# Attention and mixture of experts on one core: routed rows written to two rows per token and summed later, half of the shared experts moved behind the routed tiles, three experts split in the mixing stage

## The chip, the cores and the metric

One core of a Trainium2 chip. The metric is the device time of one execution in microseconds. The kernel before took 1180.41 us (median of three runs, 1176.11 to 1182.92).

## What is computed

Activations are 16 batches of 256 tokens of 512 values, 4096 tokens in all. A layer norm and a cross attention come first: scores are summed over the batches before the absolute value, the attention output is normalised, gated by a relu of the tokens times a matrix, projected and added to x with a factor tanh(g). A second layer norm and a mixture of experts follow. The part that the change touches most:

```
logits = x @ gate_w.T                      # 8 experts, two are chosen per token
g_sh = x @ shared_gate.T
u_sh = x @ shared_up.T
out = jax.nn.silu(g_sh) * u_sh @ shared_down.T      # 704 wide
g = jnp.einsum('nh,eih->nei', x, expert_gate)       # 352 wide, per expert
u = jnp.einsum('nh,eih->nei', x, expert_up)
y = jnp.einsum('nei,ehi->neh', jax.nn.silu(g) * u, expert_down)
out = out + jnp.einsum('neh,ne->nh', y, combine)
x = x + jnp.tanh(g_ffn[0]) * out
```

## The kernel before, in words

All matmuls work on float32 values that are split into a high and a low half, so that each product is two or three matmuls. Weights of all experts have to be split once; the halves are kept in DRAM scratch and loaded from there. Each engine runs its own program; the order of the work on each engine and on each DMA queue is written out by hand, with semaphores between them. There are three stages with a barrier in between.

**Scores** (`scores_stage`, L139 to L494) goes through the 16 batches and sums the scores. Beside it POOL splits the shared experts' weights and those of experts 2 and 3 (`split_weights`, L512).

**Mixing** (`mix_stage`, L529 to L916) has one step per batch, software-pipelined over three batches: attention output (`attend`, L850), its norm, the gate (three POOL operations, L836 to L842), the transposition (L884), the projection (L903), the second norm (DVE's `norm`, L725, whose last operation is the 128x1 product of L733), and the transposed, split tokens xt for the experts, stored to DRAM with the tokens themselves. `step` of each engine is called in a loop by `batches` (L593). SP also loads the halves of the shared weights in quarters into the ring, the large SBUF tensor, in steps 0 to 3 (L625), ahead of the step's own loads. POOL subtracts the high from the whole of the context rows two steps ahead (`c_low_part`, L826), after ACT's high half (L655), which waits for the load of c_in (L635).

**Experts** (`ffn_stage`, L919 to L1562) has two parts. First the shared experts: 16 batches of 6 units, 96 units (NS). A unit is an up-projection (`up_shared`, L1450) into PSUM, silu on ACT, a product on DVE, the split by ACT (L1124) and DVE (L1316), and a down-projection (`down_shared`, L1462), two units behind. After a batch DVE adds the result times the gate to the row x1 (`acc_of`, L1327) and SP stores it to the output. In between run the routing arithmetic on DVE (the dictionary `routing`, spread over units 1 to 12), and on POOL the table: 64 indirect writes (`put`, L1401) put the token's number and weight into the slot of its expert, and the table is read back (L1407). Experts 0, 1 and 4 to 7 are split here too, a chunk every second unit: `chunk_high_of` on ACT, `chunk_low_of` on DVE, stores to DRAM.

Then 71 routed tiles (NJ) of 128 slots, sorted by expert. Per tile: POOL gathers the token rows (`fetch`, L1417), PE turns them (`turn_x`, L1477), ACT and DVE split them (L1168, L1361), `up_routed` (L1524), silu and product, `turn_h` (L1498), a split, `down_routed` (L1539), the scaling by ACT (`y_of`, L1176), and POOL adds the rows to the output in DRAM with an accumulating indirect DMA (`scatter`, L1427). POOL's queue holds fetch i and scatter i-6 in turn. Two tiles may add to the same token, so each scatter waits until the one before has landed:

```
            def scatter(j, k):
                pool.wait_ge(y_ready, j + 1)
                wait_alone(pool, scattered[1 - k], 16 * ((j + 1) // 2), passed)
                pool.indirect_dma_start(io["out_rows"], bass.IndirectOffsetOnAxis(ap=slots[:, j, 0:1], axis=0),
                                        y_out(j), None, compute_op=ALU.add).then_inc(scattered[k], 16)
```

PE's loop over the tiles is up(j+1), turn_x(j+2), turn_h(j), down(j-1). The weights lie in four buffers of the ring; SP loads expert x, in 7 pieces with a wait after each (L1084 to L1100), when the tiles of expert x-4 are done.

Of the kernel before, what the change touches and what calls it, by code (L numbers as in the profile page):

```python
# [28 lines left out]
P = 128  # L29
# [51 lines left out]
PIECES = 7  # L81
# [57 lines left out]
def scores_stage(nc, io, keep):  # L139
    ctx = ExitStack()  # L140
    with ctx:
# [51 lines left out]
        a_ready, a_high, upper_set = sem("a_ready"), sem("a_high"), sem("upper_set")  # L193
        gates_loaded, wht_loaded, warmed, s_abs = sem("gates_loaded"), sem("wht_loaded"), sem("warmed"), sem("s_abs")
        a_split, mix_loaded, mix_high = sem("a_split"), sem("mix_loaded"), sem("mix_high")
        pool_chain, tanh_done, passed = sem("pool_chain"), sem("tanh_done"), sem("passed")
# [38 lines left out]
        def _(act):  # L235
            act.wait_ge(eps_set, 1)

            act.activation(warm[:, :], eps[:, :], ACT.Sqrt).then_inc(warmed, 1)
# [61 lines left out]
            act.activation(gates[:, 2:4], gates[:, 0:2], ACT.Tanh).then_inc(tanh_done, 1)  # L300
# [107 lines left out]
        def _(pool):  # L408
# [8 lines left out]
            pool.memset(at_hi[:, :, 1, 0:P].bitcast(F32), 1.0).then_inc(upper_set, 1)  # L417
            pool.memset(at_lo[:, :, 1, 0:P].bitcast(F32), 0.0).then_inc(upper_set, 1)
# [110 lines left out]
def mix_stage(nc, io, keep):  # L529
    ctx = ExitStack()  # L530
    with ctx:
# [22 lines left out]
        wo_hi, wo_lo = high.take([KC, DIM]), high.take([KC, DIM])  # L554
        wr = sb("wr", [P, KC, E], F32)
# [31 lines left out]
        passed = sem("passed2")  # L587
# [5 lines left out]
        def batches(e, step):  # L593
            for b in range(4):
                step(b, b % 2)
            with e.Fori(0, (B - 6) // 2) as i:
                step(2 * i + 4, 0)
                step(2 * i + 5, 1)
            for b in range(B - 2, B + 2):
                step(b, b % 2)  # L600

        @block.sync
        def _(sp):
# [5 lines left out]
            sp.dma_start(keep["slots"][:, :, :], io["blank"]).then_inc(consts_in, 16)  # L609
            for q in range(2):  # L610
                sp.wait_ge(keep["gate_store"][q], 16 * B)
# [9 lines left out]

            def step(b, k):
                if isinstance(b, int) and b < 4:

                    sp.dma_start(keep["ring"][:, b * quarter:(b + 1) * quarter].bitcast(F32),  # L625
                                 io["shared_whole"][:, b * quarter:(b + 1) * quarter]).then_inc(keep["shared_loaded"][b], 16)
# [20 lines left out]
        def _(act):  # L647
# [33 lines left out]

            u_high_part(0)

            def step(b, k):
# [11 lines left out]
                if is_between(b, 0, B - 1):  # L696
                    u_high_part(b + 1)
                if is_between(b - 2, 0, B):
# [12 lines left out]
                if is_between(b, 0, B - 2):  # L711
                    c_high_part(b + 2, k)
                if is_between(b - 1, 0, B):
                    norm_x(b - 1, 0)
# [108 lines left out]
        def _(pool):  # L823
# [5 lines left out]
            pool.wait_ge(consts_in, 112)  # L829

            def step(b, k):
                if is_between(b, 0, B):
                    for q in range(2):
# [8 lines left out]
                        pool.tensor_tensor(z[:, k, q, :], nrm[:, q, :], w_in[:, k, q, :], ALU.mult).then_inc(z_ready, 1)  # L842
                if is_between(b, 0, B - 2):
                    c_low_part(b + 2, k)

# [3 lines left out]
        def _(pe):  # L849
# [18 lines left out]
            def step(b, k):  # L868
# [37 lines left out]
                if isinstance(b, int) and b == 2:  # L906
                    pe.wait_ge(consts_in, 112)
# [11 lines left out]
def ffn_stage(nc, io, keep):  # L919
    ctx = ExitStack()  # L920
    with ctx:
# [20 lines left out]
        acc = sb("acc", [P, 2, DIM], F32)  # L942
        halves = sb("halves", [P, 2, 2 * INT], F32R)
# [14 lines left out]
        put_rec = sb("put_rec", [P, 2, 2, 2, 2], I32)  # L958
# [3 lines left out]
        blank_row = pair[:, 3, :]  # L962

# [15 lines left out]
        h_pad, passed = sem("h_pad"), sem("passed3")  # L979
        pool_zero, pad_store = sem("pool_zero"), sem("pad_store")  # L980
        chain, exp_in, exp_out, top_ready = sem("chain3"), sem("exp_in"), sem("exp_out"), sem("top_ready")
        rank_made, slots_ready, experts_ready = sem("rank_made"), sem("slots_ready"), sem("experts_ready")
        table_clear, staged, table_loaded = sem("table_clear"), sem("staged"), sem("table_loaded")
# [735 lines left out]
```

## Time and profile before

| | us |
|---|---|
| median of three runs | 1180.41 |
| the profiled execution, its own time | 1184.38 |
| its span, first to last instruction | 1182.4 |
| PE busy (matmul) | 1061.8 |
| DVE, ACT, POOL busy | 601.9, 496.4, 574.3 |
| mean granted clock of TensorE | 0.943 of full speed |

Times in rows are in us from the start of the span. PE is TensorE's matmuls and PEld its weight loads, which run beside them; DVE is VectorE, ACT ScalarE, POOL GpSimd, SP the queue that issues most transfers. Busy time says what an engine did, not what it was waited for. Some durations on PE are modelled, so the distance between two starts is a better measure of pace than a duration.

### The profile page before, as it was taken

How to read it: one execution, taken by the hardware profiler on the slowest of the kernel's cores; microseconds unless marked ns; L12 is line 12 of the kernel's file. 1: busy time of each engine (PE TensorE's matmuls, PEld its weight loads, DVE VectorE, ACT ScalarE, POOL GpSimd, SP SyncE). 2: the span in 40 equal slices, each digit the busy share in tenths (PEclk: the TensorE clock that was granted, in tenths of full speed). 3: DMA queues.
4: the chain of work that ended last, by engine and by line, in shares of the span. 5: the costliest groups of instructions: out<-in, count | busy, mean ns of one | idle time of the engine just before them, and what ended most of it. 6: DMA issues, size and time to landing. Idle time of an engine off the chain costs nothing. (4 is left out here: it accounts for less than half of the span.)

```text
span 1182.4 us, 21222 instructions
## 1 busy us (share of the span) xinstructions
PE 1061.8 (90%) x6586; PEld 954.7 (81%) x6586; DVE 601.9 (51%) x1170; ACT 496.4 (42%) x953; POOL 574.3 (49%) x531
## 2 busy tenths in 40 slices
PE   5999997799999999699999999899988988988980
PEld 4999887788898988688999999788877777877770
DVE  6756755577777677476555555333223223322220
ACT  3433455445555655244444444334333333333330
POOL 7889861756557564017773001144444444444442
PEclk7999999788899898799999999999999999999995
DMA  9998865686656664636699998588888877555543
GB/s 360 327 312 299 288 229 195 268 301 226 235 191 219 213 229 163 241 96 195 193 325 319 315 327 274 163 199 209 199 198 188 197 158 176 98 89 90 92 72 44
DMA packets 102508, 251.58 MB, mean 213 GB/s; under 512 B 13184, under 2 KB 21888, under 8 KB 101664
## 3 DMA queue, kind: packets, MB, share of 16 engines
q1 hardware_dynamic: 65760, 160.93, 40.0%
q0 software_dynamic: 24704, 63.93, 24.5%
q10 hardware_dynamic: 11968, 25.69, 5.8%
q8 instruction: 49, 0.80, 0.3%
q14 instruction: 27, 0.22, 0.1%
HBM read 146.30 MB, written 104.21 MB: 212 GB/s over the span
## 5 line engine op out<-in xcount | busy, mean ns | idle before, releaser
L1524 PE MATMUL mm_ps<-ring,xt 128*128 x1136 | 197.0, 326 | 3.6 <-issue 2.2
L1524 PEld LDWEIGHTS mm_ps<-ring,xt 128*128 128x128 f32 x1136 | 188.1, 190 | 11.9 <-issue 6.3
L1450 PEld LDWEIGHTS mm_ps<-xt,ring 128*128 128x128 f32 x1408 | 179.6, 191 | 17.0 <-issue 9.2
L1450 PE MATMUL mm_ps<-xt,ring 128*128 128x256 f32 x1408 | 181.7, 282 | 8.8 <-DMA xt<-xt_s 8.2
L1351 DVE SCALAR_TENSOR_TENSOR h<-silu,mm_ps 128x352 f32<-128x352 f32 x71 | 37.0, 521 | 244.4 <-ACT silu L1158 244.4
L1539 PE MATMUL mm_ps<-ring,ht_split 128*128 (+1 forms) x426 | 119.6, 417 | 9.6 <-issue 7.7
L1427 POOL DMA_INDIRECT out_dram<-pair,slots x36 | 57.3, 1591 | 115.5 <-issue 104.2
L1539 PEld LDWEIGHTS mm_ps<-ring,ht_split 128*128 128x128 f32 (+1 forms) x426 | 77.2, 191 | 36.3 <-issue 24.4
L1427 POOL DMA_INDIRECT out_dram<-route,slots x35 | 55.6, 1589 | 104.6 <-issue 87.1
L903 PE MATMUL y_ps<-ring 128*128 128x512 f32 x384 | 96.6, 409 | 7.7 <-DVE ring L780 7.7
L1462 PE MATMUL mm_ps<-ring,a_split 128*128 128x512 f32 x352 | 97.5, 396 | 3.3 <-DVE a_split L1316 3.3
L451 PE MATMUL w_ps<-ring 128*128 128x512 f32 x384 | 97.2, 402 | 2.4 <-ACT w_out L260 2.2
L903 PEld LDWEIGHTS y_ps<-ring 128*128 128x128 f32 x384 | 74.5, 198 | 26.4 <-DVE ring L780 10.9
L836 POOL TENSOR_TENSOR w_out<-w_out,affine 128x512 f32<-128x512 f32 x32 | 41.2, 1289 | 111.7 <-ACT w_out L669 111.7
L1158 ACT ACTIVATE silu<-mm_ps 128x352 f32<-128x352 f32 x71 | 33.0, 464 | 141.7 <-PE mm_ps L1524 141.7
L1417 POOL DMA_INDIRECT pair<-xn_s,slots x36 | 35.8, 994 | 113.5 <-issue 96.9
L451 PEld LDWEIGHTS w_ps<-ring 128*128 128x128 f32 x384 | 71.0, 192 | 17.3 <-ACT w_out L260 2.7
L1401 POOL DMA_INDIRECT table_s<-put_rec,put_at x64 | 67.3, 1051 | 27.5 <-issue 14.3
L1462 PEld LDWEIGHTS mm_ps<-ring,a_split 128*128 128x128 f32 x352 | 59.6, 189 | 10.5 <-DVE a_split L1316 3.7
L1361 DVE SCALAR_TENSOR_TENSOR xt<-xt,x_ps 128x512 fp32r<-128x512 f32 x71 | 48.8, 687 | 37.4 <-ACT xt L1168 35.6
L861 PE MATMUL u_ps<-ring 128*128 128x256 f32 x384 | 58.0, 315 | 5.1 <-issue 3.6
L861 PEld LDWEIGHTS u_ps<-ring 128*128 128x128 f32 x384 | 55.4, 223 | 5.9 <-issue 5.9
(183 smaller groups left out, 1915.9 us busy)
## 6 DMA issues: line engine op xcount, KB each, us to landing
ring<-expert_s SPq DMA_DIRECT2D x36, 640.0 KB, 5.7
x_in<-x_dram SPq DMA_DIRECT2D x32, 512.0 KB, 6.0
xt_s<-xt_split SPq DMA_DIRECT2D x32, 512.0 KB, 2.6
xt<-xt_s SPq DMA_DIRECT2D x32, 512.0 KB, 5.9
ring<-shared_s SPq DMA_DIRECT2D x4, 2112.0 KB, 10.3
pair<-gu_dram SPq DMA_DIRECT2D x24, 352.0 KB, 5.0
ct_in<-ctx_t_dram SPq DMA_DIRECT2D x16, 512.0 KB, 6.6
c_in<-ctx_dram SPq DMA_DIRECT2D x16, 512.0 KB, 6.6
```

The lines of the kernel that those rows point to most:

```text
L451: mm = pe.matmul(w_ps[:, :], a[:, k, q, c, :], w[:, c, :], start=(c == 0 and n == 0), stop=(c == KC - 1 and n == 2))
L836: pool.tensor_tensor(nrm[:, q, :], nrm[:, q, :], affine[:, 0, :], ALU.mult).then_inc(pool_chain, 1)
L861: mm = pe.matmul(u_ps[:, i, (h % 2) * S:(h % 2 + 1) * S], c[:, k, kt, h * HD:(h + 1) * HD], a[:, h, kt, :], start=(n == 0), stop=(n == 5))
L903: mm = pe.matmul(y_ps[:, q, :], a[:, q, c, :], w[:, c, :], start=(c == 0 and n == 0), stop=(c == KC - 1 and n == 2))
L1351: dve.scalar_tensor_tensor(out=h[:, k, 0:INT], in0=silu[:, k, :], scalar=SPLIT, in1=gu_routed(k, 1), op0=ALU.mult, op1=ALU.mult).then_inc( ...
L1361: dve.scalar_tensor_tensor(out=xt[:, k, 0, 1, :], in0=xt[:, k, 0, 0, :].bitcast(F32), scalar=1.0 - SPLIT, in1=x_ps[:, :], op0=ALU.mult, op ...
L1401: pool.indirect_dma_start(io["table_cells"], bass.IndirectOffsetOnAxis(ap=put_at[:, k, r, q:q + 1], axis=0), put_rec[:, k, r, q, :], None) ...
L1427: pool.indirect_dma_start(io["out_rows"], bass.IndirectOffsetOnAxis(ap=slots[:, j, 0:1], axis=0), y_out(j), None, compute_op=ALU.add).then ...
L1450: mm = pe.matmul(gu_shared(k, side), ring[:, at:at + P], xt[:, b % 2, :, p, c * P:(c + 1) * P], start=(c == 0 and p == 0), stop=(c == KC - ...
L1462: mm = pe.matmul(y_shared(b, q), a_split[:, n % 4, p, q * P:(q + 1) * P], ring[:, at:at + DIM], start=(r == 0 and p == 0), stop=(r == SR))
L1524: mm = pe.matmul(gu_routed(k, side), xt[:, k, 0, p, c * P:(c + 1) * P], ring[:, bass.ds(r * EXW + at, INT)], start=(c == 0 and p == 0), st ...
L1539: mm = pe.matmul(y_routed(k), ht[0:rows, k, p, c * P:(c + 1) * P], ring[0:rows, bass.ds(r * EXW + part_start(p, KC + c), DIM)], start=(c = ...
```

## The change

- A routed row is no longer added to the output. The table has a third entry, the destination: token's first choice goes to row t of a scratch tensor y_s, its second to row 4096 + t, and empty slots to spare rows. The write is a plain indirect DMA with four semaphores, and no write waits for the one before.
- Shared experts: batches 0 to 7 (NE = 48 units) run ahead of the routed tiles as before, but are stored to a scratch tensor acc_s. Batches 8 to 15 run behind the routed tiles. While they do, POOL sums for each batch two rows of y_s and, for an early batch, acc_s, for a late one x1; DVE adds the late shared result to that. SP loads the parts in five rotating sets, and stores the output.
- The halves of the shared weights stay in the ring, so the routed experts have two buffers, each loaded in 4 pieces when the expert before last is done.
- Experts 4, 5 and 6 are split in the mixing stage: 21 chunks in its first 14 steps, the high half on ACT, the low half on POOL, load and store on SP. The halves lie in the end of the ring, so the shared weights are loaded in steps 4 to 6 and, the last quarter, in step 16. The loops over the steps are written out.
- In the shared units, the routing arithmetic runs in units 0 to 8. Blank rows and their two stores are gone.

```diff
-PIECES = 7
+PIECES = 4
+TA = 8
+LATE = B - TA
+SETS = 5
...
         def batches(e, step):
-            for b in range(4):
+            for b in range(B + 2):
                 step(b, b % 2)
-            with e.Fori(0, (B - 6) // 2) as i:
...
+        def chunks_in(b, late):
+            if not 0 <= b < 2 * MIXED // 3:
+                return []
+            first = 3 * (b // 2)
+            if b % 2 == 0:
+                return [first] if late else []
+            return [first + 2] if late else [first + 1]
...
# SP, mixing
             def step(b, k):
-                if isinstance(b, int) and b < 4:
-                    sp.dma_start(keep["ring"][:, b * quarter:(b + 1) * quarter].bitcast(F32),
...
+                if 4 <= b < 7:
+                    load_shared(b - 4)
+                if b == B:
+                    for i in range(2):
+                        sp.wait_ge(split_store[i], 16 * len(range(i, MIXED, 2)))
+                    load_shared(3)
...
+                for m in chunks_in(b - 1, False) + chunks_in(b - 1, True):
+                    store_split(m)
+                    if m + 2 < MIXED:
+                        load_raw(m + 2)
...
# POOL, mixing
+                for m in chunks_in(b, False):
+                    chunk_low_of(m)
                 if is_between(b, 0, B - 2):
                     c_low_part(b + 2, k)
+                for m in chunks_in(b, True):
+                    chunk_low_of(m)
...
         RS = SR + 1
-        NS = B * RS
+        NE = RS * TA
+        NS = RS * B
         FIRST = (0, 1)
-        LATER = (4, 5, 6, 7)
+        LATER = (7,)
...
         def buffer_start(x):
-            return (x + 2) % 4 * EXW
+            return (2 + x % 2) * EXW
...
# SP, experts
             for x in range(2, E):
-                if x < 4:
-                    sp.wait_ge(down_made, NS)
...
+                last = sp.value_load(ends[0:1, x - 2:x - 1], min_val=NE, max_val=NE + NJ)
+                sp.wait_ge(down_made, last)
...
+            def load_parts(i):
+                b, late = (TA + i // 2, True) if i % 2 == 0 else (i // 2, False)
+                wait(sp, combined, 2 * (i - SETS + 1))
+                loaded = parts_loaded[i % SETS]
+                for r in range(2):
+                    sp.dma_start(part(i, r), io["y_batch"](r, b)).then_inc(loaded, 16)
+                sp.dma_start(part(i, 2), io["x1_batch" if late else "acc_batch"](b)).then_inc(loaded, 16)
+
+            sp.wait_ge(gu_made, NE + NJ)
+            load_xt(TA + 1)
+            sp.wait_ge(down_made, NE + NJ)
+            for k in range(4):
+                sp.wait_ge(scattered[k], 16 * len(range(k, NJ, 4)))
...
+            for i in range(SETS):
+                load_parts(i)
+            for i in range(LATE):
+                b = TA + i
+                sp.wait_ge(combined, 4 * i + 4)
+                sp.dma_start(io["out_batch"](i), early_sum(i)).then_inc(early_store[i % 2], 16)
+                for m in (SETS + 2 * i, SETS + 2 * i + 1):
+                    if m < 2 * LATE:
+                        load_parts(m)
+                if 1 <= i < LATE - 1:
+                    load_xt(b + 1)
+                if i >= 1:
+                    sp.wait_ge(acc_ready, 2 * b)
+                    sp.dma_start(io["out_batch"](b - 1), late_sum(i - 1)).then_inc(late_store[(i - 1) % 2], 16)
...
# DVE, experts
-            routing = {1: second_expert, 2: differences, 3: weights, 6: starts, 7: bases, 8: places, 9: table_places,
-                       12: tile_experts}
+            routing = {0: second_expert, 1: differences, 2: weights, 3: starts, 4: bases, 5: places, 6: table_places,
+                       8: tile_experts}
...
# POOL, experts
+                pool.tensor_copy(put_rec[:, k, :, :, 1], dest[:, :, two_tiles]).then_inc(staged, 1)
...
             def scatter(j, k):
                 pool.wait_ge(y_ready, j + 1)
...
-                wait_alone(pool, scattered[1 - k], 16 * ((j + 1) // 2), passed)
-                pool.indirect_dma_start(io["out_rows"], bass.IndirectOffsetOnAxis(ap=slots[:, j, 0:1], axis=0),
-                                        y_out(j), None, compute_op=ALU.add).then_inc(scattered[k], 16)
+                pool.indirect_dma_start(io["y_rows"], bass.IndirectOffsetOnAxis(ap=slots[:, j, 1:2], axis=0),
+                                        y_out(j), None).then_inc(scattered[j % 4], 16)
...
+            def combine(i):
+                total = late_sum(i // 2) if i % 2 == 0 else early_sum(i // 2)
+                pool.wait_ge(parts_loaded[i % SETS], 48 * (i // SETS + 1))
+                if i >= 4:
+                    pool.wait_ge((late_store, early_store)[i % 2][i // 2 % 2], 16 * (i // 4))
+                pool.tensor_tensor(total, part(i, 0), part(i, 1), ALU.add).then_inc(combined, 1)
+                pool.wait_ge(combined, 2 * i + 1)
+                pool.tensor_tensor(total, total, part(i, 2), ALU.add).then_inc(combined, 1)
...
+            for i in range(2 * LATE):
+                combine(i)
...
# PE, experts
                 if j + 1 < NJ:
                     up_routed(j + 1, 1 - k)
+                else:
+                    up_shared(NE)
...
+            up_shared(NE + 1)
             down_routed(NJ - 1, (NJ - 1) % 2)
+            for n in range(NE + 2, NS + 2):
+                if n < NS:
+                    up_shared(n)
+                down_shared(n - 2)
```

## Rows read from the trace of the kernel before

**Rows 1.** Windows by stage: busy us (instructions) per engine, PEclk, DMA share, GB/s.
```profile
192.00:484.00 292.00, 267.39 (x1664) 243.88 (x1664) 204.21 (x419) 150.44 (x272) 165.19 (x110) 0.88 0.65 232
...
622.00:744.00 122.00, 122.00 (x879) 114.60 (x878) 67.28 (x133) 54.75 (x125) 11.87 (x16) 1.00 0.87 297
759.00:1143.00 384.00, 350.36 (x1973) 304.81 (x1973) 113.86 (x205) 143.79 (x271) 167.36 (x129) 0.99 0.70 154
```

**Rows 2.** Timeline, PE's last matmuls: start us, us, engine, line, operation.
```profile
1147.67 3.27 PE L1539 MATMUL mm_ps<-ring,ht_split 128*128 x12
```

**Rows 3.** Single lines (ns min/median/max, first and last start), then groups (busy, mean ns).
```profile
L1427 POOL DMA_INDIRECT out_dram<-pair,slots x36: 1552/1592/1645, 766.1 to 1167.7; - x36
L1427 POOL DMA_INDIRECT out_dram<-route,slots x35: 1552/1592/1597, 778.4 to 1173.2; - x35
...
L1401 POOL DMA_INDIRECT table_s<-put_rec,put_at x64 | 67.3, 1051 | 27.5 <-issue 14.3 <-POOL put_rec L1396 12.8 <-DMA table_s<-put_rec,put_at 0.3
...
L1316 DVE SCALAR_TENSOR_TENSOR a_split<-a_split,h 128x256 fp32r<-128x256 f32 x80 | 34.1, 427 | 35.0 <-ACT a_split L1124 34.9
```

**Rows 4.** Timeline, PE in the routed stretch: up-projections 2 and 70, and one tile's weight loads.
```profile
758.95 2.84 PE L1524 MATMUL mm_ps<-ring,xt 128*128 x16 [1.35 <-DVE xt L1361]
...
1121.26 2.56 PEld L1524 LDWEIGHTS mm_ps<-ring,xt 128*128 128x128 f32 x16 [0.27 <-issue]
...
1126.21 2.65 PEld L1524 LDWEIGHTS mm_ps<-ring,xt 128*128 128x128 f32 x16
...
1143.00 2.73 PE L1524 MATMUL mm_ps<-ring,xt 128*128 x16
```

**Rows 5.** DMA issues: count, KB each, median us from issue to landing.
```profile
ring<-expert_s SPq DMA_DIRECT2D x36, 640.0 KB, 5.7
...
ring<-shared_s SPq DMA_DIRECT2D x4, 2112.0 KB, 10.3
...
out_dram<-acc SPq DMA_DIRECT2D x32, 256.0 KB, 3.6
```

**Rows 6.** Timeline, PE: start of the shared units, and batch 7's last up-projection.
```profile
492.06 8.51 PE L1450 MATMUL mm_ps<-xt,ring 128*128 128x256 f32 x48 [8.15 <-DMA xt<-xt_s]
...
619.66 1.11 PE L1450 MATMUL mm_ps<-xt,ring 128*128 128x256 f32 x8
```

**Rows 7.** The table: places ready (DVE), read back (POOL), landing of it and of gathers.
```profile
524.88 0.23 DVE L1281 SCALAR_TENSOR_TENSOR table_at<-small 128x64 int32<-128x64 f32 x1
...
637.67 0.59 POOL L1407 DMA_DIRECT2D slots<-table_s  x1 [5.79 <-DMA table_s<-put_rec,put_at]
...
slots<-table_s POOLq DMA_DIRECT2D x1, 71.0 KB, 4.4
...
DMA to landing us min/median/max: 3.3/5.3/7.3
```

**Rows 8.** Timeline and one line, mixing (L521 from the scores stage): POOL beside DVE.
```profile
262.35 2.36 POOL L826 TENSOR_TENSOR ring<-c_in,ring 128x1024 fp32r<-128x1024 f32 x1 [3.74 <-ACT ring L655]
262.69 2.04 DVE L733 SCALAR_TENSOR_TENSOR x_rstd<-x_mv,x_rstd 128x1 f32<-128x1 f32 x1
...
341.51 5.76 PE L903 MATMUL y_ps<-ring 128*128 128x512 f32 x24 [0.36 <-DVE ring L780]
346.61 2.81 POOL L826 TENSOR_TENSOR ring<-c_in,ring 128x1024 fp32r<-128x1024 f32 x1
349.48 0.16 DVE L733 SCALAR_TENSOR_TENSOR x_rstd<-x_mv,x_rstd 128x1 f32<-128x1 f32 x1
...
L521 POOL TENSOR_TENSOR ring<-stage,ring x28: 1282/1700/1973, 10.1 to 168.4; 128x704 fp32r<-128x704 f32 x16, 128x512 fp32r<-128x512 f32 x9, 96x512 fp32r<-96x512 f32 x2, 64x512 fp32r<-64x512 f32 x1
```

**Rows 9.** Timeline, start of mixing: SP's issues of wo and c_in, ACT after c_in.
```profile
192.68 0.34 SPq L604 DMA_DIRECT2D x_xn<-wo_dram  x1
...
198.87 0.63 SPq L635 DMA_DIRECT2D c_in<-ctx_dram  x1
...
212.69 1.06 ACT L655 ACTIVATE ring<-c_in 128x1024 fp32r<-128x1024 f32 x1 [6.18 <-DMA c_in<-ctx_dram]
```

More of the change, by code:

```diff
@@ L554, in mix_stage @@
         wo_hi, wo_lo = high.take([KC, DIM]), high.take([KC, DIM])
+        stage = sb("stage2", [P, 2, 2 * INT], F32)
+        MIXED = 3 * NC
+        parts = keep["ring"][:, 2 * EXW - 8 * INT:2 * EXW].rearrange("p (a b c) -> p a b c", a=2, b=2)
         wr = sb("wr", [P, KC, E], F32)
@@ L593, in batches, with mix_chunk @@
         def batches(e, step):
-            for b in range(4):
+            for b in range(B + 2):
                 step(b, b % 2)
-            with e.Fori(0, (B - 6) // 2) as i:
[L597 to L600, printed above, removed]
+        def mix_chunk(m):
+            x, c = 4 + m // NC, m % NC
+            rows, width = chunk_shape(c)
+            return x, c, stage[0:rows, m % 2, 0:width], parts[0:rows, m % 2, :, 0:width]
+        def chunks_in(b, late):
[5 more added lines that the diff above has]
+            return [first + 2] if late else [first + 1]
         @block.sync
@@ L987, in ffn_stage @@
         xt_loaded, acc_loaded, acc_store = two("xt_loaded"), two("acc_loaded"), two("acc_store")
+        parts_loaded, combined = [sem(f"parts_loaded{i}") for i in range(SETS)], sem("combined")
+        late_store, early_store = two("late_store"), two("early_store")
         gu_made, silu_ready, h_ready = sem("gu_made"), sem("silu_ready"), sem("h_ready")
@@ L991, in ffn_stage @@
         xg_loaded, xe_made, xe_high, xe_low = [sem(f"xg_loaded{k}") for k in range(4)], sem("xe_made"), sem("xe_high"), sem("xe_low")
-        y_ready, scattered, ex_loaded = sem("y_ready"), two("scattered"), sem("ex_loaded")
+        y_ready, scattered, ex_loaded = sem("y_ready"), [sem(f"scattered{k}") for k in range(4)], sem("ex_loaded")
         AHEAD = 6
@@ L1067, in _ @@
                 load_acc(0, q)
-            for n in range(NS + RS):
+            for n in range(NE + RS):
                 b, r, _ = of_step(n)
-                if r == 0 and 1 <= b < B - 1:
+                if r == 0 and 1 <= b < TA - 1:
                     load_xt(b + 1)
@@ L1120, in high_shared @@
                 b, r, k = of_step(n)
-                act.wait_ge(h_ready, n + 1)
-                wait(act, down_made, n - 3)
+                act.wait_ge(h_ready, unit(n) + 1)
+                wait(act, down_made, unit(n - 4) + 1)
                 if r < SR:
@@ L1141, in store_split @@
                 act.dma_start(io["expert_pair"](x, c), parts[m % 2][0:rows, :, 0:width].bitcast(F32)).then_inc(split_store[m % 2], 16)
-            for n in range(NS):
+            for n in range(NE):
                 silu_shared(n)
@@ L1193, in _ @@
                     y_of(j - 1, 1 - k)
-            y_of(NJ - 1, (NJ - 1) % 2)
+            for n in range(NE, NS):
+                silu_shared(n)
+                high_shared(n)
+                if n == NE:
+                    y_of(NJ - 1, (NJ - 1) % 2)
         @block.vector
@@ L1335, in _ @@
             first_expert()
-            for n in range(NS):
+            for n in range(NE):
                 b, r, _ = of_step(n)
@@ L1375, in _ @@
                 ht_low_of(j, k)
+            for n in range(NE, NS):
+                b, r, _ = of_step(n)
+                h_shared(n)
+                low_shared(n)
+                if b > TA and r in (3, 4):
+                    acc_of(b - 1, r - 3)
+            for q in range(2):
+                acc_of(B - 1, q)
         @block.gpsimd
```

263 lines of the change are left out of this document (166 added, 97 removed).

## The prediction

> **What bounds the kernel now.** I read the windows by stage first, then the timeline at each stage's edges, then single lines for prices. Mixing runs from 192 to 484 us with PE busy 92% at a granted clock of 0.88. The shared experts run to 744; in their second half PE is busy all the time. In the routed stretch PE is busy only 91% at clock 0.99 [rows 1]. Behind it no matmul runs: the last ends at 1150.9 [rows 2], while accumulating scatters start until 1173.2 [rows 3]. The span ends at 1182.4, so the tail is 31.5 us.
>
> The routed stretch is paced by POOL, not PE. An accumulating scatter takes 1.59 us to issue and each waits for the landing of the one before, so 71 of them start from 766.1 to 1173.2, one every 5.8 us [rows 3]. Up-projections 2 and 70 start at 758.95 and 1143.00: 5.65 us a tile. Where the gathered rows are there in time, a tile takes 4.95 us (weight loads at 1121.26 and 1126.21) [rows 4]. That difference is what the first part of the change can give.
>
> **Routed tiles: -47.6.** A plain indirect write of rows is not in the trace. The nearest row is the table write, 1.05 us, the far one the accumulating scatter, 1.59 [rows 3]. With four semaphores and no wait on the one before, POOL needs two issues a tile, 2.1 to 2.7 us and small gaps, under 4.95 either way. So PE paces: 68 x (5.65 - 4.95) = 47.6. Ends: 5.10 a tile (-37) and 4.85 (-54).
>
> **Expert loads: +4.** Two buffers are left of four. The load for expert x starts when x-2 has ended, and its time is the tiles of x-1, minus 2, times a tile. Counted from the reference's router the tiles are 9, 9, 9, 9, 8, 8, 7, 9, so 34.7, 29.7 or 24.7 us. There are four pieces instead of seven: three of 1280 KB and a tail. 640 KB land in 5.7 us and 2112 KB in 10.3 [rows 5]; on the line between them 1280 KB take 7.7, so a load takes 3 x 7.7 + 5 + gaps = 29. Only the one beside the 7-tile expert is late, by 4. Ends: 0 and 12.
>
> **The table: +24.** POOL's table loop stays as long, but only 8 batches of shared work hide it. That work starts at 492.06, and batch 7's last up-projection stands at 619.66 [rows 6]; with its down-projection, 621.7, it is 129.6 us long, and 1 more because the routing work is packed into the first units: 130.6. Before, the table's places are ready at 525.1, and its read back is issued at 637.67 and lands 4.4 later, 117 in all [rows 7]. Routing moves up three units of 2.75, so the places are ready 25 after the start. One more small copy in each of 16 groups is between 0 and a table write's 1.05 each [rows 3]; copies of 4 elements are near the low end, so 5. Then a fetch, 5.3 to land [rows 7]: 25 + 117 + 5 + 0.3 + 5.3 = 152.6. PE idles for 22; with the packing and 1 for a restart at half clock, 24. Ends: 18 and 30. This is a new wait, and nothing lies behind it to fill it.
>
> **The tail: -26.** Before 31.5; after, the last down-projection is followed by two vector adds and one 0.5 MB store (256 KB land in 3.6 [rows 5]), about 5.5. The eight late batches cost PE 15.3 us each wherever they stand (eight in the 122 us window [rows 1]), so moving them is free. POOL's 32 adds of 128x1024 at 2.4 to 2.8 [rows 8] are 83 us beside 119 of PE.
>
> **Late xt loads: +30.** Count from T0, when the last scatter has landed and SP may load the parts of the sums, about 5.7 after the last routed matmul. SP then issues five sets of three 0.5 MB transfers, 1.57 MB each. xt for batch 10 is issued behind sets 5 to 8, two output stores and four finished sums. PE wants it 25.5 after the last routed matmul, at T0+20. How does such a queue behave? At mixing's start c_in was issued at 198.87, and ACT got it at 212.69 after a wait of 6.2. Counted in the code from wo at 192.68, 6.1 MB had been asked for on SP by then, 2.1 MB of shared weights among them: 305 GB/s with the start-up in it [rows 9]. So a small load lands behind what was asked for before it. The second shared window moved 297 GB/s at share 0.87, which is 341 when full [rows 1]. Nine sets, two stores and xt itself are 14.2 + 1.05 + 1.05 = 16.3 MB: 47.7 us and 2 to start, T0+49.5. PE stands still for 29, and 1 for the clock. If xt overtook the rest it would still wait for four sums (2 + 4.6 + 4 x 5.5 = T0+29): the near end is 9, the far one 34. From there on 15.3 us of PE a batch stand against 5.25 MB, 15.4 us of DMA: just even.
> The Trainium skill (DMA: Bandwidth & Descriptors, Queues, rings and completion order) says that on each DMA engine the descriptors of a ring are consumed in order. By that rule this term is 29, without it 9; the trace agrees with it, with 13.8 us for c_in.
>
> **Mixing: +12.** 21 chunks of experts 4 to 6 are split there, 1.5 a step, each 1.7 us on POOL [rows 8]. PE already waits 0.36 us for DVE's half of the transposed rows (341.51), so DVE's chain sets the step. What counts is whether POOL holds DVE. Line 733's 128x1 product takes 0.16 us at 349.48 but 2.04 at 262.69, where POOL's subtraction had begun at 262.35 for 2.36; both end together. In a normal step that subtraction (346.61, 2.81) ends just ahead of DVE [rows 8]. Now a chunk follows it at once, and in odd steps another one pushes it 1.7 later, onto the product. Seven odd steps at 1.7 make 12; the even ones are a race that I count at 0. The shared weights no longer delay c_in in steps 0 to 3 but do in 4 to 6: even, within 4. Ends: -4 and 30. Traffic grows by 1.6 MB a step, 96 GB/s on 232, and the share from 0.65 to about 0.9 [rows 1], below full. The unrolled step loops cost nothing that a row shows: the shared stage's matmuls are unrolled too and run without gaps. The blank row, its two stores and the dropped semaphores lay beside waits: 0.
>
> **Late sums against DVE: +3.** Line 1316 works on two SBUF tensors in 0.43 us [rows 3], while POOL only issues transfers. Beside long adds it may wait; PE's lead of two units takes up most of that. Ends 0 and 22.
>
> **Sum:** -47.6 + 4 + 24 - 26 + 30 + 12 + 3 = -0.6. On the profiled execution's 1184.4 that is 1183.8. That execution lies 4.0 above the median, 1180.4, so on the median's footing the forecast is 1179.8. Gains and costs are near 73 us each. A measurement of this kernel can tell about 0.5%, 5.9 us, from no change.
>
> **Rivals.**
> (A) The new stalls are small: xt waits 9, and the chunks fall into POOL's idle time. For it: POOL is busy 165 of mixing's 292 us [rows 1]. Against: c_in's 13.8 us and line 733's 2.04. It is -20 for xt and up to -32 with mixing: 1148 to 1160. Chance 0.30.
> (B) Slower, by POOL holding DVE. Every mixing step loses 2.0 us, as at 262.69 (28 instead of 12), and in the late stretch one low half gets through per POOL add, 2.6 + 0.43 = 3.0 us a unit instead of 2.55, over 40 units +18 instead of +3. Together +31: 1211, half of it 1195. The point from which it decides is one held product in each even step too. For it: 262.69. Against: POOL has gaps where DMA paces its sums. Chance 0.22.
> The Trainium skill (GPSIMD Engine Reference, Specifications) says that GpSimd shares its SBUF interfaces with VectorE and contends with instructions that have two SBUF inputs; line 1316 is such a one. By that rule alone the time is at B's end. The trace agrees at 262.69; no row shows line 1316 beside a POOL add.
> (C) Expert loads bind. If a load keeps about 40 us (seven times 5.7), it is late by 5 to 15 each time, +40 in all: 1220. Chance 0.06.
> (D) The change doesn't free the tiles: plain writes or gathers still pace them at 5.65, and the 47.6 are lost: 1227. Chance 0.04.
> My own case has 0.38; its own range is 1165 to 1195.
>
> **How the numbers follow.** With 2 in 10 left out, the range goes from below A's low end, since its routed tiles may also take 4.85, to B's upper part: 1146 to 1209. Faster by over 0.5%, below 1174.5: A's 0.30 and 0.11 of my case. Within 0.5%: 0.19 of my case and 0.03 of B. Slower: the rest, 0.37.
>
> **What would show it.** Up-projections every 4.95 us, with no DMA wait of the transposes. PE idle for some 22 us before the first transpose of gathered rows, released by the gather. One idle of 25 to 30 us before batch 10's up-projection, released by the DMA of xt. Line 733 at 1.5 to 2 us in odd steps of mixing. No more than 6 us behind the last matmul. I am wrong in the main if the xt wait is under 10, if mixing grows by nothing or by over 25, or if tiles take over 5.2.

## The result, and the profile after

The changed kernel takes 1220.9 us (median of four, 1219.5 to 1226.8) beside 1180.6 for the kernel before. The ratio of the two is 1.036, with a 95% interval of 1.031 to 1.040; every ratio below is one to the kernel before and has its interval in brackets. It is slower by 40 us, outside the forecast range of 1146 to 1209. The profiled execution has a span of 1217.8, against 1182.4.

The difference of the spans, cut at the same places of both timelines:

| part | measured | forecast |
|---|---|---|
| mixing (first shared matmul 492.06, now 507.52) | +15.5 | +12 |
| early shared batches | +0.2 | +1, in the table's term |
| places, table, gathers, up to routed tile 2 | +12.7 | +24 |
| routed tiles 2 to 70 | -32.3 | -47.6 |
| late shared batches, from up-projection 70 to the last matmul | +66.1 | +30 |
| behind the last matmul | -26.7 | -26 |
| expert loads | 0 | +4 |
| late sums against DVE (inside the late batches) | 0.6 | +3 |

They add up to 35.5, beside 35.4 between the spans. The largest miss is the late stretch: it takes 196.4 us, where its last two routed tiles (7.9) and eight batches (122.4), timed in the kernel before, make 130.3. First PE there: the waits from 1000 us on, the first two of the up-projections that they stand before, and windows of 50 us (columns as in [rows 1]).

```profile
PE mm_ps L1607 <- DMA xt<-xt_s: 54.1, 6, 22.9
```

```profile
1076.23 3.65 PE L1607 MATMUL mm_ps<-xt,ring 128*128 128x256 f32 x16 [22.88 <-DMA xt<-xt_s]
1080.65 2.00 PE L1607 MATMUL mm_ps<-xt,ring 128*128 128x256 f32 x16
...
1102.20 3.78 PE L1607 MATMUL mm_ps<-xt,ring 128*128 128x256 f32 x16 [8.91 <-DMA xt<-xt_s]
```

```profile
1030.00:1080.00 50.00, 27.12 (x183) 25.22 (x182) 15.26 (x23) 8.65 (x23) 22.14 (x9) 0.76 0.90 342
1080.00:1130.00 50.00, 32.59 (x211) 29.99 (x210) 17.85 (x28) 10.35 (x26) 17.53 (x9) 0.84 0.58 210
1130.00:1180.00 50.00, 36.51 (x227) 33.73 (x227) 16.65 (x28) 10.44 (x26) 21.00 (x9) 0.84 0.50 179
```

There are six waits (the last of only 0.3 us) instead of the one that was forecast. Behind a wait the clock is low: 16 up-projection matmuls take 3.65 to 3.78 us where 2.00 is usual, and the granted clock is 0.55 of full from 1076.2 to 1080.0, near the lower of its two levels (1.2 GHz), and 1.00 from 1080.6 to 1085.0. The windows speak against plain bandwidth for all waits but the first. DMA is busy 90% in the first window, and only 58% and 50% in those where PE still waits. So something orders the transfers. One round of it, first POOL's sums, then SP's issues:

```profile
1077.63 2.41 POOL L1585 TENSOR_TENSOR acc<-ring 128x1024 f32<-128x1024 f32 x1 [17.30 <-DMA out_dram<-acc]
1080.12 2.42 POOL L1587 TENSOR_TENSOR acc<-acc,ring 128x1024 f32<-128x1024 f32 x1
1082.48 2.65 POOL L1585 TENSOR_TENSOR pair<-ring 128x1024 f32<-128x1024 f32 x1
1085.22 2.48 POOL L1587 TENSOR_TENSOR pair<-pair,ring 128x1024 f32<-128x1024 f32 x1
1103.60 2.37 POOL L1585 TENSOR_TENSOR rows<-ring 128x1024 f32<-128x1024 f32 x1 [15.90 <-DMA out_dram<-rows]
```

```profile
1087.72 0.39 SPq L1217 DMA_DIRECT2D out_dram<-pair  x1
1088.15 1.39 SPq L1202 DMA_DIRECT2D ring<-y_s  x2
1089.58 0.54 SPq L1203 DMA_DIRECT2D ring<-acc_s  x1
1090.16 1.01 SPq L1202 DMA_DIRECT2D ring<-y_s  x2
1091.21 0.48 SPq L1203 DMA_DIRECT2D ring<-x_s  x1
1091.74 0.95 SPq L1141 DMA_DIRECT2D xt<-xt_s  x2
1092.98 0.39 SPq L1225 DMA_DIRECT2D out_dram<-rows  x1
```

Four adds take 10.1 us (1077.63 to 1087.7). SP waits for all four, then issues an early store, parts, xt, and last the late store from `rows`, at 1092.98; that is 5.3 us. That store lands 10.6 us later, and only then may POOL write its next sum into `rows`, at 1103.60. Together 26.0 us, and PE needs 15.3 a batch. The xt that PE waits for (L1141) stands in this round too.

The routed tiles and the transition. Up-projections 2 and 70 start at 664.92 and 1016.65, 5.17 us a tile; the first one below is the wait for the gathered rows; the last matmul starts at 1212.34.

```profile
649.71 1.09 PE L1637 MATMUL x_ps<-ident,pair 128*128 128x128 f32 x4 [12.38 <-DMA pair<-xn_s,slots]
...
664.92 2.82 PE L1684 MATMUL mm_ps<-ring,xt 128*128 x16 [1.34 <-DVE xt L1500]
...
1016.65 2.75 PE L1684 MATMUL mm_ps<-ring,xt 128*128 x16
...
1212.34 0.74 PE L1622 MATMUL mm_ps<-ring,a_split 128*128 128x512 f32 x2 [0.56 <-DVE a_split L1454]
```

The end of the table on POOL, which answers to [rows 7]:

```profile
641.24 0.96 POOL L1545 DMA_INDIRECT table_s<-put_rec,put_at  x1 [0.30 <-issue]
643.90 0.59 POOL L1551 DMA_DIRECT2D slots<-table_s  x1 [1.70 <-DMA table_s<-put_rec,put_at]
646.36 1.01 POOL L1562 DMA_INDIRECT pair<-xn_s,slots  x1 [1.86 <-DMA slots<-table_s]
```

The last put is waited for 1.70 us (before 5.79), the table lands in about 2.4 (before 4.4), the rows 3.3 after the gather is issued (median before 5.3). In the kernel before, the shared batches and the expert halves moved at the same time (DMA share 0.93 from 637 to 643); now the share is 0.26 from 640 to 650, and each hop is shorter. The forecast had taken the hops of the loaded time. It had also priced one more small copy in each of 16 groups at 5 us, and they cost about 1: from the places to the last table write it is 105.8 us before and 106.7 now.

### The profile page after: what moved, and what is told of

Its sections match the earlier page's. It is cut to its first block and busy times, and to the rows that moved or that the text cites. A ratio compares the mean times of both kernels' runs of the same rounds, so it can differ in the third digit from the quotient of the medians.

```text
span 1217.8 us, 20613 instructions
## 1 busy us (share of the span) xinstructions
PE 1072.1 (88%) x6586; PEld 967.7 (79%) x6586; DVE 613.5 (50%) x1149; ACT 496.3 (41%) x953; POOL 644.0 (53%) x597
## 5 line engine op out<-in xcount | busy, mean ns | idle before, releaser
L1607 PE MATMUL mm_ps<-xt,ring 128*128 128x256 f32 x1408 | 190.8, 290 | 62.9 <-DMA xt<-xt_s 61.8
L1607 PEld LDWEIGHTS mm_ps<-xt,ring 128*128 128x128 f32 x1408 | 186.9, 199 | 74.1 <-DMA xt<-xt_s 56.7
L1699 PE MATMUL mm_ps<-ring,ht_split 128*128 (+1 forms) x426 | 117.5, 411 | 10.9 <-issue 10.1
L1622 PE MATMUL mm_ps<-ring,a_split 128*128 128x512 f32 x352 | 100.2, 405 | 2.0 <-DVE a_split L1454 1.3
L1568 POOL DMA_INDIRECT y_s<-pair,slots x36 | 35.8, 994 | 110.3 <-ACT pair L1304 102.0
L1440 DVE SCALAR_TENSOR_TENSOR h<-silu,mm_ps 128x256 f32<-128x256 f32 x80 | 33.5, 419 | 114.8 <-ACT silu L1245 114.3
L1245 ACT ACTIVATE silu<-mm_ps 128x256 f32<-128x256 f32 x80 | 30.6, 382 | 146.4 <-PE mm_ps L1607 146.3
L1568 POOL DMA_INDIRECT y_s<-route,slots x35 | 34.8, 993 | 102.7 <-ACT route L1304 102.7
L1450 DVE SCALAR_TENSOR_TENSOR a_split<-a_split,h 128x256 fp32r<-128x256 f32 x80 | 54.2, 678 | 35.5 <-ACT a_split L1254 35.3
```

The costliest lines, as they stand in the source:

```text
L1450: dve.scalar_tensor_tensor(out=a_split[:, n % 4, 1, :], in0=a_split[:, n % 4, 0, :].bitcast(F32), scalar=1.0 - SPLIT, in1=h[:, k, 0:S], op ...
L1568: pool.indirect_dma_start(io["y_rows"], bass.IndirectOffsetOnAxis(ap=slots[:, j, 1:2], axis=0), y_out(j), None).then_inc(scattered[j % 4], 16)
L1607: mm = pe.matmul(gu_shared(k, side), ring[:, at:at + P], xt[:, xt_buffer(b), :, p, c * P:(c + 1) * P], start=(c == 0 and p == 0), stop=(c ...
L1622: mm = pe.matmul(y_shared(b, q), a_split[:, n % 4, p, q * P:(q + 1) * P], ring[:, at:at + DIM], start=(r == 0 and p == 0), stop=(r == SR))
L1699: mm = pe.matmul(y_routed(k), ht[0:rows, k, p, c * P:(c + 1) * P], ring[0:rows, bass.ds(r * EXW + 2 * EXW + part_start(p, KC + c), DIM)], ...
```

## The experiments

Fourteen kernels. The kernel before ran beside each set on the same chip, with medians of 1184 to 1192, so times of different sets are compared by their ratios to it. "Ring" is the round above.

**1. xt ahead of the sums.** On SP, the load of xt moves to the top of the iteration:

```diff
             for i in range(LATE):
                 b = TA + i
+                if 1 <= i < LATE - 1:
+                    load_xt(b + 1)
                 sp.wait_ge(combined, 4 * i + 4)
...
-                if 1 <= i < LATE - 1:
-                    load_xt(b + 1)
```

> Only the order on SP's queue changes: xt of the next but one batch is issued at the top of each iteration, ahead of the wait for the sums. Ring theory (xt waits for POOL's sums, these for the landing of a store that SP issues behind xt): the five later waits of PE for xt (31.2 us together, and most of the 12 us of half-clock restarts) vanish, the first (22.9) stays or shrinks, since this xt is still behind five sets of parts in the queue; 1176 to 1190 us. Bandwidth theory (parts, xt and stores are more than the DMA moves in a batch): the same bytes in another order, 1215 to 1222.

Measured 1203.8, ratio 1.017 (1.013 to 1.020). PE still waits for xt 31.8 us in five waits, the first now 14.9. POOL's waits for the landing of a late store stay at 11 to 18 us but for the last.

**2. The late store on ACT's queue.**

```diff
# SP
-                if i >= 1:
-                    sp.wait_ge(acc_ready, 2 * b)
-                    sp.dma_start(io["out_batch"](b - 1), late_sum(i - 1)).then_inc(late_store[(i - 1) % 2], 16)
# ACT, loop over the late units
+                if r == SR and b > TA:
+                    i = b - 1 - TA
+                    act.wait_ge(acc_ready, 2 * b)
+                    act.dma_start(io["out_batch"](b - 1), late_sum(i)).then_inc(late_store[i % 2], 16)
```

> Only the late stores move, from SP's queue to ACT's, issued in the last unit of the following batch; xt is still behind the sums. Ring theory: POOL's waits of 13 to 17 us for its output buffer shrink to under 5, the sums of a batch end about 10 us earlier and the later waits for xt vanish, the first one of 22.9 unchanged: 1180 to 1195. Bandwidth theory: 1215 to 1222.

Measured 1213.8, ratio 1.024 (1.021 to 1.027). PE still waits for xt 49.1 us, in four waits.

**3. xt on ACT's queue**, behind the silu of a batch's last unit (`if r == SR and b + 2 < B`), all else unchanged.

> Only xt moves, to ACT's queue, issued behind the silu of the last unit of the batch whose buffer it takes; stores and parts stay on SP. Ring theory: all six waits for xt vanish, 54 us and the restarts of 12: 1150 to 1165. If the first wait is one of bandwidth (7.5 MB of parts move at the same time) rather than of place in the queue, 10 to 15 us of it are left: 1165 to 1178. Bandwidth theory for all: 1200 to 1222.

Measured 1212.0, ratio 1.024 (1.021 to 1.027). No wait for xt is left, and yet the ratio falls only from 1.036 to 1.024. PE now waits behind DVE, and DVE behind POOL:

```profile
PE mm_ps L1610 <- DVE h L1443: 28.8, 4, 8.8
```

```profile
1084.85 2.36 POOL L1588 TENSOR_TENSOR acc<-ring 128x1024 f32<-128x1024 f32 x1 [22.75 <-DMA out_dram<-acc]
...
1109.80 2.34 POOL L1588 TENSOR_TENSOR rows<-ring 128x1024 f32<-128x1024 f32 x1 [15.28 <-DMA out_dram<-rows]
...
1134.70 2.34 POOL L1588 TENSOR_TENSOR acc<-ring 128x1024 f32<-128x1024 f32 x1 [15.26 <-DMA out_dram<-acc]
```

DVE's product for the next unit is queued behind its add to the late sum, and that add waits for POOL (9.5 us before 1114.66, for instance). POOL's rounds are still 25 us apart.

**4. A quarter of the parts' bytes.** Only columns 0 to 127 of each part are loaded; the loads of the other columns are left out, and POOL's adds stay as long as they were.

> The order stays, but only 128 of the 512 columns of each part are loaded, so that the sums are wrong in the other columns: a quarter of 24 MB. Bandwidth theory: all waits for xt vanish, 1150 to 1160. Ring theory: the first (behind 7.5 MB, now 1.9) vanishes, the later ones shrink only by what the transfers in the ring are shorter (a landing of 10 us to perhaps 4), 2 to 5 us each left: 1165 to 1185.

Measured 1202.0, ratio 1.014 (1.010 to 1.017); 34.0 us of waits for xt are left, POOL's rounds are 22.7 us apart. DMA share from 1020 to 1220 falls from 0.57 to 0.37. So the bytes account for some 20 of the 54.1 us, and 34 stay with three quarters of them gone. The ring is in the main one of order and latency.

All four forecasts of the ring theory were too low, by 14 to 47 us even at their upper ends. My first form of the theory had one ring, in which xt stood. The traces show two that share the wait for the sums: xt behind SP's wait for the sums, and the late store behind that same wait, while the sums wait for the store. Cutting either leaves the other whole. The first also runs through PE, since a late store waits for the batch that waits for xt. In the changed kernel's trace it goes from the store at 1092.98 over sums (1103.60), xt (1117.63) and PE (1128.46) to the store at 1146.29: 53.3 us for two batches. The next two experiments test this form.

**5. Both links, on SP.** Each iteration issues xt, then the late store, then waits for the sums:

```diff
                 b = TA + i
+                if 1 <= i < LATE - 1:
+                    load_xt(b + 1)
+                if i >= 1:
+                    sp.wait_ge(acc_ready, 2 * b)
+                    sp.dma_start(io["out_batch"](b - 1), late_sum(i - 1)).then_inc(late_store[(i - 1) % 2], 16)
                 sp.wait_ge(combined, 4 * i + 4)
```

(the same lines are taken out behind the parts)

> The same transfers, all on SP, in another order: in each iteration first xt, then the late store of the batch before, and only then the wait for the sums with the early store and the parts. Two-ring theory (moving xt alone gave 17 us and the store alone 7, since each leaves a ring whole: xt behind the sums, and the store behind the wait for the sums that wait for a store): with both cut, POOL's sums follow the batches at 15 to 17 us instead of 24 to 26, all waits for xt but the first (15 us, behind five sets) vanish; 1170 to 1182. If the sums are bound by POOL and the landings themselves: POOL's pace stays at 22 to 24 and the total at 1198 to 1206.

Measured 1177.0, ratio 0.990 (0.985 to 0.994).

**6. Both on ACT's queue**, the edits of 2 and 3 together:

> xt and the late stores both leave SP for ACT's queue. Two-ring theory: the pace of POOL's sums is that of the batches and no wait for xt is left, 1155 to 1168, some 12 us under the kernel with the new order on SP, since the first xt is in no queue behind the parts. Bound by POOL and landings: 1198 to 1212, as with either moved alone.

Measured 1159.9, ratio 0.976 (0.972 to 0.980). POOL's waits for its output buffer, first with the order on SP, then with both on ACT:

```profile
1092.03 2.68 POOL L1585 TENSOR_TENSOR rows<-ring 128x1024 f32<-128x1024 f32 x1 [9.36 <-DMA out_dram<-rows]
...
1108.75 2.44 POOL L1585 TENSOR_TENSOR acc<-ring 128x1024 f32<-128x1024 f32 x1 [6.44 <-DMA out_dram<-acc]
...
1122.87 2.39 POOL L1585 TENSOR_TENSOR rows<-ring 128x1024 f32<-128x1024 f32 x1 [3.97 <-DMA out_dram<-rows]
```

```profile
1069.08 2.44 POOL L1589 TENSOR_TENSOR acc<-ring 128x1024 f32<-128x1024 f32 x1 [4.28 <-DMA out_dram<-acc]
...
1084.31 2.40 POOL L1589 TENSOR_TENSOR rows<-ring 128x1024 f32<-128x1024 f32 x1 [5.03 <-DMA out_dram<-rows]
```

These rounds are 14 to 17 us apart, near PE's 15.3 a batch. From up-projection 70 to the last matmul it is 150.7 us with the order on SP and 132.5 on ACT's queue, beside 196.4 in the changed kernel and 130.3 without any wait. With the order on SP one wait of 13.9 us for the first xt is left, behind five sets of parts; on ACT's queue there is no wait for xt. The same transfers and adds are made as in the changed kernel. With both on ACT's queue the window from 1020 to 1150 moves 314 GB/s at share 0.83, with the clock at 1.00.

**7. The wait of each write put back.** `scatter` also waits for `scattered[(j - 1) % 4]` to count write j-1.

> Each write of a routed row waits until the one before has landed, as in the kernel before; the rows still go to y_s. If that wait is what held the routed tiles at 5.65 us: their pace goes from 5.17 back to 5.4 to 5.65 (the plain write may land sooner than the adding one), so +16 to +33, 1236 to 1254. If the pace comes from POOL's own issuing or from PE: 5.17 stays, 1218 to 1224.

Measured 1224.9, ratio 1.031 (1.027 to 1.035), not to be told from the changed kernel's 1.036. From the first to the last routed up-projection it is 361.5 us, in the changed kernel 363.2. So behind a plain write the wait costs nothing that shows.

**8. One word of the kernel before**: the write without the adding, each still waiting for the one before. The sum over a token's rows is left out, so this is a probe and no replacement.

```diff
-                                        y_out(j), None, compute_op=ALU.add).then_inc(scattered[k], 16)
+                                        y_out(j), None).then_inc(scattered[k], 16)
```

> The kernel before with one word less: the scatter writes the row instead of adding it (the sum over a token's rows is left out), and each still waits for the landing of the one before. The changed kernel kept its 5.17 us a tile with that wait put back, so either the adding or something else of the change freed the tiles. If it is the adding (issue 1.59 and a landing of 4.9, against 0.99 and 2.7 of a plain write): tiles go from 5.65 to 5.1 to 5.2, -31 to -37, 1144 to 1152 on a before of 1181 to 1187. If it is the rest (two weight buffers, fewer loads beside it, POOL without the wait for rows): 5.5 to 5.65 stays, 1172 to 1187.

Measured 1129.6, ratio 0.948 (0.944 to 0.951), 14 us below the low end of what was expected. The scatter's line, and its landing:

```profile
L1427 POOL DMA_INDIRECT out_dram<-pair,slots x36: 967/983/993, 771.8 to 1118.3; - x36
L1427 POOL DMA_INDIRECT out_dram<-route,slots x35: 967/983/986, 781.8 to 1121.8; - x35
...
DMA to landing us min/median/max: 2.7/2.7/5.8
```

An adding write takes 1.59 us to issue [rows 3] and 4.9 to land (median of its issues); a plain one 0.98 and 2.7. At the end of the tiles, where the writes follow each other with nothing between, adding ones start 5.5 us apart (1151.12, 1156.75, 1162.30, 1167.66, 1173.15) and plain ones 3.5 (1114.77, 1118.28, 1121.80). The first is above a tile's 4.95 us of PE [rows 4], and with a gather issued between them they start 5.8 apart over the whole stretch [rows 3], which holds the tiles at 5.65; the second is below, and the wait costs nothing. Up-projections 2 and 70 start at 764.62 and 1108.77, 5.06 us a tile instead of 5.65: -40. The stretch behind the last matmul also shrinks, from 31.5 to 11.2: -20. Before, the last adding write starts 22 us behind the last matmul's end, now 5. (Up-projection 2 starts 5.7 us later in this profile, 5.0 of it from the mixing stage, which the edit does not touch. That leaves the 54.5 between the spans.) Whether adding writes without the wait would do as well was not tried: in the kernel before two of them may race on a token, and y_s holds nothing defined that could be added to.

**9, 10. The product of the norm with one SBUF tensor as input**, in the changed kernel and in the kernel before:

```diff
-                dve.scalar_tensor_tensor(out=rstd[:, q, 1:2], in0=mv[:, q, 0:1], scalar=-1.0, in1=rstd[:, q, 0:1],
-                                         op0=ALU.mult, op1=ALU.mult).then_inc(scale, 1)
+                dve.tensor_scalar(rstd[:, q, 1:2], mv[:, q, 0:1], rstd[:, q, 0:1], -1.0, ALU.mult,
+                                  ALU.mult).then_inc(scale, 1)
```

> Only the 128x1 product of the norms (L785) changes form: the reciprocal is read as a pointer scalar, so that one SBUF tensor is left as input. If the product is held because it reads two tensors of SBUF while POOL works: its mean falls from 673 ns to under 300 (x_rstd), the mixing step from 17.75 to about 17 us, the first FFN matmul comes 8 to 14 us earlier, 1207 to 1214. If the added step time is the DMA's (share 0.82 to 0.92) or ACT's chunk work: no change, 1218 to 1223.

> The same edit in the kernel before (L733), whose product has a mean of 279 and 520 ns. Holding theory: o_rstd's falls, 2 to 8 us less, 1173 to 1183. DMA theory: no change.

Measured 1204.2, ratio 1.013 (1.009 to 1.017), and 1177.5, ratio 0.991 (0.988 to 0.994). The groups of the product, changed kernel and then with the edit:

```profile
L785 DVE SCALAR_TENSOR_TENSOR x_rstd<-x_mv,x_rstd 128x1 f32<-128x1 f32 x32 | 21.6, 673 | 1.1
L785 DVE SCALAR_TENSOR_TENSOR o_rstd<-o_mv,o_rstd 128x1 f32<-128x1 f32 x32 | 13.5, 421 | 1.1
```

```profile
L785 DVE TENSOR_SCALAR x_rstd<-x_mv,x_rstd 128x1 f32<-128x1 f32 x32 | 6.9, 215 | 1.1
L785 DVE TENSOR_SCALAR o_rstd<-o_mv,o_rstd 128x1 f32<-128x1 f32 x32 | 6.9, 214 | 1.1
```

The first shared matmul comes at 501.0 in the one and 481.7 in the other. That is 6.5 earlier than in the changed kernel's profile (10 beside the mean of seven, below) and 10.4 earlier than in the kernel before. The hold was there before the change. With the product out of POOL's way in both, they are still 19 apart, so the product alone does not explain what mixing lost.

**11, 12. What mixing lost.** From the third chunk on POOL subtracts 16 columns only (low halves of experts 4 to 6 are left out); then ACT's high halves are cut to 16 columns too.

> In the mixing stage POOL subtracts only 16 columns of the chunks from the third on (low halves of experts 4 to 6 are left out); ACT's halves and all transfers stay. The first FFN matmul starts at 507 to 515 in seven profiles with this mixing stage, at 492 in the kernel before. POOL theory (its subtraction holds DVE): it starts 10 to 16 earlier, 495 to 500. ACT or DMA theory: at most 5 earlier, 504 to 511.

> As the one before, and ACT's high halves are cut to 16 columns too. If ACT's 0.74 us a chunk, in front of the copies of xt, is the larger part: the first FFN matmul starts 8 to 12 earlier than with POOL's part alone cut. If the transfers are what is left (share 0.78 instead of 0.67): no change against it, and 5 to 15 over the 492 of the kernel before.

The first shared matmul starts at 498.3 and 495.9, totals 1207.5 and 1206.9, ratios 1.016 (1.012 to 1.019) and 1.017 (1.013 to 1.020). Seven profiles with the changed mixing stage have it at 507.5 to 515.5, mean 510.9. The old mixing stage has two, 492.1 and the 497.1 of experiment 8. So the stage lost some 16, known to a few us. Leaving out POOL's subtraction takes back 12.6 of it. The 2.4 of ACT's half and the 1 or 2 that are left are less than these profiles scatter. The product of x_rstd has a mean of 209 ns in the first of the two, against 673. POOL held it, and not in the odd steps alone:

```profile
244.60 1.61 DVE L785 SCALAR_TENSOR_TENSOR x_rstd<-x_mv,x_rstd 128x1 f32<-128x1 f32 x1
...
341.18 1.61 DVE L785 SCALAR_TENSOR_TENSOR x_rstd<-x_mv,x_rstd 128x1 f32<-128x1 f32 x1
...
358.96 1.18 DVE L785 SCALAR_TENSOR_TENSOR x_rstd<-x_mv,x_rstd 128x1 f32<-128x1 f32 x1
```

The step at 341.18 is an odd one, with two chunks; 244.60 and 358.96 are even steps, which the forecast had counted at 0. Over all, the seven odd steps hold the product for 9.5 us and six even ones for 6.7, beside 3.8 in the kernel before.

**13. Both repairs**: the kernel of 6 with the product of 9.

> xt and the late stores on ACT's queue (1159.9 measured) and the norm's product with a pointer scalar (10 to 17 us less in the changed kernel, 12 in the kernel before). Both act in different stages, so they add: 1143 to 1152, if each is what it was read as.

Measured 1142.8, ratio 0.963 (0.958 to 0.967).

**14. The other held operation.** The low half of the transposed rows (L839) also reads two SBUF tensors, and in 9 it grew to 5.76 us where POOL ran three subtractions in a row. It now reads the rows in PSUM:

```diff
-                                                 scalar=1.0 - SPLIT, in1=xt[:, q, :], op0=ALU.mult,
+                                                 scalar=1.0 - SPLIT, in1=t_ps[:, q, :], op0=ALU.mult,
# PE, ahead of the logits' matmuls
+                        pe.wait_ge(xt_low, 2 * (b - 2) + q + 1)
```

> On top of e10_best, the low half of the transposed rows (L839, two SBUF tensors, median 1.56 us and up to 5.75 beside POOL's subtractions) reads the rows from PSUM instead of their copy in SBUF; the logits' matmuls wait for it. If only inputs that are both in SBUF are held: its mean falls to under 0.8 us, and the mixing step from 17 to 16 to 16.5 us, 5 to 12 less than e10_best, 1131 to 1138. If the copy is held for another reason: mean over 1.3 and no gain; if the logits' new wait costs what is won: mean 0.7 and 1139 to 1146.

Measured 1129.1, ratio 0.949 (0.942 to 0.956). L839 in 13, then in 14:

```profile
L839 DVE SCALAR_TENSOR_TENSOR xt_split<-xt_split,xt_f 128x512 fp32r<-128x512 f32 x32 | 46.0, 1478 | 15.0 <-ACT xt_split L757 15.0
```

```profile
L839 DVE SCALAR_TENSOR_TENSOR xt_split<-xt_split,t_ps 128x512 fp32r<-128x512 f32 x32 | 20.6, 684 | 15.3 <-ACT xt_split L757 15.3
```

The first shared matmul moves from 496.6 to 484.5. This kernel holds the whole change and is 5% faster than the kernel before. The 5% are not all the change's: the edit of the product alone gave the kernel before 0.9% (experiment 10), and what the edit of L839 would give it was not tried.

## Why the prediction was wrong

- **Late xt loads: +30 forecast, +66.1 measured.** This is the step that failed, at its sentence "From there on 15.3 us of PE a batch stand against 5.25 MB, 15.4 us of DMA: just even." It compared the two rates and did not follow who waits for whom. The first wait was right in kind (22.9 us, 29 forecast; the 47.7 and 2 under it make T0+49.7, not 49.5, which changes nothing). Five more came, 31 us, and about 12 us go to restarts at the low clock. Experiments 5 and 6 show the cause: with the same bytes in another order the late stretch is 46 and 64 us shorter. The prediction had named what stood ahead of xt in the queue, but of the late store only its bytes, not that POOL's next sum waits for its landing.
- **Routed tiles: -47.6 forecast, -32.3 measured.** The size: 4.95 was one tile [rows 4], the measured pace is 5.17, beyond the far end of 5.10. PE sits idle for 10 us before down-projections there and for under 1 in experiment 8, with no releaser that the profile names; the cause stays open. The reason was also incomplete. I put the gain down to the removed wait; 7 and 8 show that the plain form of the write is enough, with the wait kept. Whether removing the wait alone would be enough is not shown.
- **The tail: -26 forecast, -26.7 measured.** The amount is right. Experiment 8, which leaves the sums out, gets some 20 of it without moving any shared expert behind the tiles.
- **The table: +24 forecast, +12.7 measured**, below the range's 18. The wait is there and has the releaser named; every hop was priced with landings of a loaded queue (8 us too much in all), and the extra copies with 5 where 1 came.
- **Mixing: +12 forecast, 15.5 in the profile and some 16 over several.** The mechanism was right for the odd steps, with 9.5 us where 12 was forecast; the race of the even steps went the other way. That was rival B's condition, but the even steps hold 1.1 us each, not its 2.0. B's other half, a late stretch slowed by POOL's hold, did not come: L1450's mean rose from 427 to 678 ns, but in the late stretch PE waited for it only 0.6 us. The Trainium skill (GPSIMD Engine Reference, Specifications) says that GpSimd's SBUF interfaces contend with VectorE instructions that have two SBUF inputs. In mixing the trace agrees (2.84 us against 0.16); in the late stretch the held operation was not on the path.
- **Expert loads: +4 forecast, 0 measured.** No wait of an up-projection for them; 1280 KB landed in 6.0 us, not 7.7.
- Of the rivals, none had this case. C's 1220 is near the measured time, but its mechanism did not occur.
- Apart from the late stretch, the misses add up to only 3 us: the forecast had the tiles 15 and mixing 3 us too good, the table 11 and the expert loads 4 too bad. That they cancel is luck. And none of the three signs named for being wrong in the main appeared (a first wait of 22.9, mixing +15.5, tiles at 5.17); the waits of the later batches had no sign of their own.

## What to carry to other kernels

Where one queue issues loads, stores and waits in a written order, compare more than bytes with time: follow one buffer through the order, from its write to the landing that frees it, and add up the waits that lie between. If the sum is longer than the period of the work, a ring sets the pace, and moving one link may show little. Loads that depend on little should be issued ahead of waits that depend on much. Before building around a costly wait, probe what is waited for: here one word of the write, changed alone, showed 61 us. To use them a kernel still has to put the rows somewhere and sum them, and this redesign gave them back in its late stretch until the order of the queue was mended.

## What the runs showed of the hardware

- An accumulating indirect write of 128 rows of 2 KB took 1.59 us to issue and 4.9 to land, a plain one 0.98 and 2.7. Each waiting for the one before, they started 5.5 and 3.5 us apart.
- DVE operations with two SBUF tensors as inputs were held while POOL worked: a 128x1 product up to 2.84 us instead of 0.16, a 128x512 one up to 5.76 instead of 0.68. With one input as a pointer scalar the product was 0.21 each time, and with one input in PSUM the larger one 0.68 in all 32 (680 to 690 ns). The Trainium skill (SBUF — State Buffer, Who interferes with whom) says that a DVE instruction with at most one SBUF input stays clear of GpSimd outside the two-port modes; these rows agree with it, if the pointer scalar is not counted as an input.
- Hops on lightly used queues were shorter than the same hops under load: 2.4 us at a DMA share of 0.26 instead of 4.4 at 0.93 for the table's read.
